# Expert down projections into a bank per tile, copied by ScalarE, in a layered attention and expert kernel

**Profile.** One profiled execution on the slowest core, in us unless ns is written; L12 is line 12 of the kernel. 1 busy time (PEld: TensorE's weight loads), 2 busy tenths in 40 slices (PEclk: granted clock), 3 DMA queues, 4 the chain that ended last, 5 costly groups with the idle time before them and its releaser, 6 DMA issues. The chain is left out here.

```text
span 2750.2 us, 49953 instructions
## 1 busy us (share of the span) xinstructions
PE 2310.0 (84%) x19922; PEld 1246.2 (45%) x19922; DVE 1634.5 (59%) x3487; ACT 1432.4 (52%) x2129; POOL 627.0 (23%) x549
## 2 busy tenths in 40 slices
PE   3378888888898999999998898988878788997884
PEld 2011132123232243335534455555768755676874
DVE  5799998999983033316404853645657656563653
ACT  1067766766668978886684355343312144443221
POOL 4110000011011021113303213232351344332422
PEclk7599999999999999999999999999989988899997
DMA  5620000001010021122411215142474533255663
GB/s 139 212 82 14 14 25 13 14 25 43 22 30 22 18 56 44 30 64 65 101 34 52 61 48 141 42 137 83 120 219 140 164 92 99 81 144 149 195 187 116
DMA packets 167518, 229.47 MB, mean 83 GB/s; under 512 B 21608, under 2 KB 91760, under 8 KB 167160
## 3 DMA queue, kind: packets, MB, share of 16 engines
q1 hardware_dynamic: 154936, 207.39, 26.4%
q0 software_dynamic: 8192, 16.79, 2.1%
q10 hardware_dynamic: 4160, 2.10, 0.3%
HBM read 151.81 MB, written 74.95 MB: 82 GB/s over the span
## 5 line engine op out<-in xcount | busy, mean ns | idle before, releaser
L1228 ACT ACTIVATE PT<-PS 128x1024 f32<-128x1024 f32 (+4 forms) x1216 | 1037.3, 913 | 524.4 <-PE PS L1055 501.8
L1432 DVE TENSOR_REDUCE MS<-PS 128x2 f32<-128x1024 f32 (+3 forms) x736 | 774.5, 1096 | 111.7 <-PE PS L1036 108.0
L1072 PE MATMUL PS<-PT,VA 128*9 128x512 f32 (+9 forms) x6720 | 566.5, 442 | 24.7 <-ACT PT L1228 22.1
L1055 PE MATMUL PS<-QO,KO 51*128 51x512 bf16 (+11 forms) x3360 | 447.9, 306 | 73.4 <-DVE MS L1432 40.4
L1036 PE MATMUL PS<-KO,QO 48*128 48x512 bf16 (+3 forms) x1984 | 298.1, 327 | 82.7 <-DVE MS L1432 58.2
L1055 PEld LDWEIGHTS PS<-QO,KO 51*128 51x128 bf16 (+4 forms) x3360 | 152.8, 94 | 419.8 <-ACT PT L1228 139.1
L1121 PE MATMUL PS<-SG,WB 128*128 128x128 f32 x2208 | 296.3, 289 | 34.2 <-DMA WB<-in_mW 27.5
L1250 ACT ACTIVATE HM<-PS 128x384 f32<-128x384 f32 x184 | 90.1, 490 | 434.4 <-PE PS L1121 434.4
L1121 PEld LDWEIGHTS PS<-SG,WB 128*128 128x128 f32 x2208 | 278.5, 204 | 42.2 <-DMA WB<-in_mW 32.5
L1036 PEld LDWEIGHTS PS<-KO,QO 48*128 48x128 bf16 (+1 forms) x1984 | 111.3, 97 | 351.1 <-DVE MS L1432 164.7
L1461 DVE RECIPROCAL RC<-PS 128x16 f32<-128x16 f32 x144 | 36.2, 251 | 356.8 <-PE PS L1082 356.2
(11 more groups left out here) (175 smaller groups left out, 2516.4 us busy)
## 6 DMA issues: line engine op xcount, KB each, us to landing
WB<-in_mW SPq DMA_DIRECT2D x184, 384.0 KB, 3.7
scr_o<-OB SPq DMA_DIRECT2D x40, 256.0 KB, 2.8
PT<-scr_y SPq DMA_DIRECT2D x16, 512.0 KB, 4.7
KO<-scr_k_full SPq DMA_DIRECT2D x32, 204.0 KB
scr_k_full<-PQ SPq DMA_DIRECT2D x24, 256.0 KB
scr_q_full<-PQ SPq DMA_DIRECT2D x24, 256.0 KB
QO<-scr_q_full SPq DMA_DIRECT2D x32, 192.0 KB
scr_q_causal<-PQ SPq DMA_DIRECT2D x24, 256.0 KB
```

Of the source, the lines that this page charges most:

```text
L1055: p = mm(pb[0:kn, h2, at:at + tn], k[:, k0:k0 + kn], q[:, t0:t0 + tn], start=not masked, stop=True, skip_group_check=masked)
L1072: p = mm(bank[32 * h:32 * h + D + 1, c0:c0 + tn], va[0:kn, :], pt[0:kn, h % 2, at:at + tn], start=s["first"] and j == 0, stop=s["last"] an ...
L1228: e = activation(pt[0:r, :, a:b], ps[0:r, :, a:b], ACT.Exp, scale=s["A"].scale)
L1432: v.tensor_reduce(to, got, AX.X, ALU.max).then_inc(S["top"], 1)
```

**Starting point.**

| | before |
|---|---|
| median of 3 runs | 2750.03 us (2747.05 to 2750.08) |
| profiled execution, its own time | 2752.02 us |
| its span | 2750.2 us |
| PE busy | 2310.0 us (84%) |
| PEld busy (weight loads, beside PE) | 1246.2 us (45%) |
| DVE busy | 1634.5 us (59%) |
| ACT busy | 1432.4 us (52%) |
| POOL busy | 627.0 us (23%) |
| mean granted clock of TensorE | 0.931 of full speed |

**Computes.**

```python
def _L1_ffn_ref(x, gate_w, rms_w, W1, W2, W3):     # 8 experts, top 2, 128 -> 352 -> 128
    y = _rmsnorm(x, rms_w)
    logits = jnp.einsum('bsd,ed->bse', y, gate_w)
    vals, idx = jax.lax.top_k(logits, K)
    w = jax.nn.softmax(vals, axis=-1)
    w_full = jnp.einsum('bsk,bske->bse', w, jax.nn.one_hot(idx, E, dtype=x.dtype))
    up = jnp.einsum('bsd,end->bsen', y, W1)
    gate = jnp.einsum('bsd,end->bsen', y, W2)
    h = jax.nn.silu(up) * gate
    out = jnp.einsum('bsen,emn->bsem', h, W3)
    comb = jnp.einsum('bsem,bse->bsm', out, w_full)
    return x + comb
...
x = x + _L1_ffn_ref(x, ...)          # after the windowed attention
x = x + _L1_attn_b_ref(x, ...)       # the attention with sinks
x = x + _L1_ffn_ref(x, ...)
```

**Modification.** Every `down` takes one bank of RA for itself; when it is done, ScalarE copies the 128 columns to the tile's quarter of the group's SG buffer, the one that holds the group's turned tokens (the tile's own `up` has read that quarter by then), and the store reads SG. The group's hold on a bank of RP, the copy by VectorE and the use of OB fall away. SG and HM have three buffers instead of two. SG is given back only when the group's store has landed, not after its last `up`. The loads of weights are tied to the start of the group's SG and, within a group, of the load before them. The planner's HOP is 185 ns instead of 170, so the order of steps and the choice of buffers may differ anywhere in the kernel.

```diff
-HOP = 170.0
+HOP = 185.0
...
-    VA, O, QO, KO, PT, SG = Ring("VA", 3), ..., Ring("PT", 6), Ring("SG", 2)
-    MS, MT, RC, OB, HM, GA, RG, WB = ..., Ring("OB", 2), Ring("HM", 2), Ring("GA", 1), Ring("RG", 4), Ring("WB", 4)
+    VA, O, QO, KO, PT, SG = Ring("VA", 3), ..., Ring("PT", 6), Ring("SG", 3)
+    MS, MT, RC, OB, HM, GA, RG, WB = ..., Ring("OB", 2), Ring("HM", 3), Ring("GA", 1), Ring("RG", 4), Ring("WB", 4)
...
-                    group = dict(yt=s.use["yt"], ready=[s["slot_turn"]], up=[], po=None, rg=None)
+                    group = dict(yt=s.use["yt"], ready=[s["slot_turn"]], up=[], rows=[], rg=None)
                 wl = add("weights", [("sp", 2 * ISSUE, "")], dict(slots=slots), dict(wb=WB), leaves=dict(WB=int(t % GROUP == 0)), t=t, b=b,
-                         po=group["po"], dmas=lambda s: [("w_in%s" % s.use["wb"].i, 1, 2500, 1400)])
+                         yt=group["yt"], behind=wb if t % GROUP else None, dmas=lambda s: [("w_in%s" % s.use["wb"].i, 1, 2500, 1400)])
                 wb = wl.use["wb"]
                 s = add("up", [("pe", 1340, "up_mm"), ("act", on_act(DW), "up_tanh"), ("dve", 1150, "gated")],
-                        dict(src=group["ready"], w=[wl["dma"]], before=group["up"][-1:]),
-                        dict(bank=RB, hm=HM, po=RP) if t % GROUP == 0 else dict(bank=RB, hm=HM), t=t, group=group, wb=wb)
-                group["po"] = s.use.get("po", group["po"])
+                        dict(src=group["ready"], w=[wl["dma"]], before=group["up"][-1:]), dict(bank=RB, hm=HM), t=t, group=group, wb=wb)
...
-                down = add("down", [("pe", 750, "down_mm")], dict(src=[s["gated"]], w=experts_in, slots=slots, before=[down["down_mm"]] if t % GROUP else []),
-                           dict(rg=RG) if t % GROUP == 0 else {}, hm=s.use["hm"], t=t, b=b, n=n, group=group)
+                down = add("down", [("pe", 750, "down_mm"), ("act", on_act(128), "rows")],
+                           dict(src=[s["gated"]], w=experts_in, slots=slots, before=[down["down_mm"]] if t % GROUP else []),
+                           dict(bank=RA) if t % GROUP else dict(bank=RA, rg=RG), hm=s.use["hm"], t=t, b=b, n=n, group=group)
...
+                group["rows"].append(down["rows"])
+                down.use["bank"].give(down["rows"])
                 s.use["hm"].give(down["down_mm"])
                 if t % GROUP == n - 1:
-                    group["yt"].give(*group["up"])
-                    s = add("rows", [("dve", on_dve(128 * n), "rows")], dict(src=[down["down_mm"]]), dict(ob=OB), po=group["po"], n=n)
-                    group["po"].give(s["rows"])
                     group["rg"].give(down["down_mm"])
-                    ob = s.use["ob"]
-                    s = add("rows_out", [("sp", ISSUE, "")], dict(rows=[s["rows"]]), b=b, ob=ob, t0=t + 1 - n, n=n,
-                            dmas=lambda s, ob=ob: [("rows_out%s" % ob.i, 1, 2200, 800)])
-                    ob.give(s["dma"])
+                    s = add("rows_out", [("sp", ISSUE, "")], dict(rows=group["rows"]), b=b, yt=group["yt"], t0=t + 1 - n, n=n,
+                            dmas=lambda s: [("rows_out%s" % s["yt"].i, 1, 2200, 800)])
+                    group["yt"].give(s["dma"])
...
-                w.wait_all(po.after)
+                w.wait_all(s.use["bank"].after)
                 for c in range(3):
-                    p = mm(RP[po.i][:, 128 * i:128 * i + 128], hm[:, 128 * c:128 * c + 128], W3[:, bass.ds(first + 128 * c, 128)],
+                    p = mm(RA[s.use["bank"].i][:, 0:128], hm[:, 128 * c:128 * c + 128], W3[:, bass.ds(first + 128 * c, 128)],
                            start=c == 0, stop=c == 2)
...
+            def down(s):      # ScalarE
+                at = 128 * (s["t"] % GROUP)
+                w.wait_ge("down_mm", s.signals["down_mm"].value)
+                activation(SG[s["group"]["yt"].i][:, at:at + 128], RA[s.use["bank"].i][:, 0:128], ACT.Copy).then_inc(S["rows"], 1)
...
-            def rows_(s):     # VectorE
-                n = 128 * s["n"]
-                w.wait_all(s.needs["src"])
-                w.wait_all(s.use["ob"].after)
-                v.tensor_copy(OB[s.use["ob"].i][:, 0:n], RP[s["po"].i][:, 0:n]).then_inc(S["rows"], 1)
...
-                              OB[s["ob"].i][:, 0:128 * n].rearrange("p (n c) -> p n c", c=128)).then_inc(S[s.signals["dma"].name], 16)
+                              SG[s["yt"].i][:, 0:128 * n].rearrange("p (n c) -> p n c", c=128)).then_inc(S[s.signals["dma"].name], 16)
```

More of the change, by code:

```diff
@@ L348, in streams @@
     XN, XT, HB, QK, TT, PQ = Ring("XN", 1), Ring("XT", 2), Ring("HB", 3), Ring("QK", 1), Ring("TT", 1), Ring("PQ", 1)
-    VA, O, QO, KO, PT, SG = Ring("VA", 3), Ring("O", 2), Ring("QO", 4), Ring("KO", 4), Ring("PT", 6), Ring("SG", 2)
-    MS, MT, RC, OB, HM, GA, RG, WB = Ring("MS", 1), Ring("MT", 1), Ring("RC", 2), Ring("OB", 2), Ring("HM", 2), Ring("GA", 1), Ring("RG", 4), Ring("WB", 4)
+    VA, O, QO, KO, PT, SG = Ring("VA", 3), Ring("O", 2), Ring("QO", 4), Ring("KO", 4), Ring("PT", 6), Ring("SG", 3)
+    MS, MT, RC, OB, HM, GA, RG, WB = Ring("MS", 1), Ring("MT", 1), Ring("RC", 2), Ring("OB", 2), Ring("HM", 3), Ring("GA", 1), Ring("RG", 4), Ring("WB", 4)
     weights, zeroed, ones_in, experts_in = given("c1", 0, 20000.0), [], [], []
@@ L716, in experts @@
             xn.give(*read, *placed)
-            rows_out, group, load, turns, down = [], None, None, [], None
+            rows_out, group, load, turns, down, wb = [], None, None, [], None, None
             for t in range(SLOT_TILES):
@@ L827, in program @@
         PT = [sb("PT%d" % i, [128, 1024]) for i in range(6)]
-        SG = [sb("SG%d" % i, [128, 512]) for i in range(2)]
+        SG = [sb("SG%d" % i, [128, 512]) for i in range(3)]
         MS = sb("MS0", [128, 32, 2])
@@ L838, in program @@
         NWK = T2[:, 0:640].rearrange("p (a k) -> p a k", a=4)
-        HM = [sb("HM%d" % i, [128, DW]) for i in range(2)]
+        HM = [sb("HM%d" % i, [128, DW]) for i in range(3)]
         W3, WB = sb("W3", [128, NEXP * DW]), [sb("WB%d" % i, [128, 2 * DW]) for i in range(4)]
@@ L1127, in down @@
                 group_, t = s["group"], s["t"]
-                i, hm, po = t % GROUP, HM[s["hm"].i], group_["po"]
+                i, hm = t % GROUP, HM[s["hm"].i]
                 w.wait_all(s.needs["w"])
@@ L1250, in up @@
                 activation(HM[s.use["hm"].i][:, :], RB[s.use["bank"].i][:, 0, 0:DW], ACT.Tanh, scale=0.5).then_inc(S["up_tanh"], 1)
+            def down(s):
+                at = 128 * (s["t"] % GROUP)
+                w.wait_ge("down_mm", s.signals["down_mm"].value)
+                activation(SG[s["group"]["yt"].i][:, at:at + 128], RA[s.use["bank"].i][:, 0:128], ACT.Copy).then_inc(S["rows"], 1)
             work = dict(turn=turn, squares=squares, mixed=mixed, widen=widen, q_global=q_global, latent=latent, k_padded=k_padded,
-                        scores=scores, out=out_, gate_exp=gate_exp, slot_turn=slot_turn, up=up)
+                        scores=scores, out=out_, gate_exp=gate_exp, slot_turn=slot_turn, up=up, down=down)
             for s in plan.order["act"]:
@@ L1562, in vector_program @@
                         qk_squares=qk_squares, qk_rstd=qk_rstd, qk_scaled=qk_scaled, top=top, tops=tops, tops_turn=tops_turn, divide=divide, route=route,
-                        ranks=ranks, gate_w=gate_w, up=up, rows=rows_, combine=combine, scaled_dirs=scaled_dirs, mbd=mbd)
+                        ranks=ranks, gate_w=gate_w, up=up, combine=combine, scaled_dirs=scaled_dirs, mbd=mbd)
             for s in plan.order["dve"]:
```

**Forecast.** The prediction took PE to set the pace in the expert layers, so only its waiting could be won: 2750 - 23 (third HM) + 5 (choice of bank) = 2732 us, with a range of 2700 to 2764 us.

**After the run.** The kernel now needs 4.0% less time.

| | before | after |
|---|---|---|
| median | 2749.96 us (10 runs) | 2642.07 us (9 runs, 2629.9 to 2648.3) |
| ratio to before, 95% interval | | 0.9601 [0.9581, 0.962] |
| profiled execution: its time, its span | 2752.02, 2750.2 us | 2646.18, 2643.1 us |
| mean granted clock of TensorE | 0.931 | 0.939 |

What follows compares the result with a forecast made beforehand.

Steps and rivals of the forecast that it cites:

- the freed accumulator and the new order of steps: In the expert layers, the released accumulator bank and the changed step order: counted as zero, with some spread.
- the main gain: At the down projections' wait for HM, a third HM takes away four tenths of 56.0 us, about 23 us.
- a rival: HM's waits come from DVE's order, so nothing is won; blocked pair adds waits; about 2770 us; slower had chance 0.24.
- ScalarE's copy: 184 added copies of 128 columns on ACT, about 0.36 us each, 66 us in all, counted as nothing.
- Fewer free pairs of banks for scores: A down takes bank 5, blocking the third pair; ten more score waits for an exp cost 5 us.
- the rival's price for the blocked pair of banks: At the score matmuls, some 45 more waits of 0.46 us from the blocked pair; slower had chance 0.24.

**Why the prediction was wrong.**

**The main cause is that the loads of weights no longer stand behind an accumulator bank.** Before, the planner could place the loads of tiles 2 to 4 of a group only once the group's first up projection had begun, and that up could begin only when one of two accumulator banks, which attention uses too, was free. The change cuts this chain in two places: it ties the loads to something else, and its first up needs no accumulator. With the tie of the loads alone changed, and banks, copies, buffers and HOP (the planner's time from one engine's signal to another's start) as before, the kernel took 2678.6 us, 72 us faster, and with HOP 185 it took 2660.7 us, 89 us faster, while HOP 185 by itself changed nothing (ratio 0.9995). With a third HM beside it the gain was 93 us at HOP 170 and 119 us at 185; the whole change gained 108.

**The step that failed: a part of the diff was left out of the sum.** The prediction went from the wait for HM to the buffer HM, and it put the freed accumulator and the new order of steps at zero. It never asked what the group's hold gated besides the down projections. PE had waited 0.6 us for the copy out of the accumulator, and that was taken to say that the hold was free. It says only that no instruction stood ready in line for the bank; the cost sat in the order in which the planner had laid out the instructions, and showed as waits for HM and for weights. The two zeros stood for 72 us by the tie of the loads alone.

**The planner says the same, and it needs no chip.** The planner in the kernel's source can be run by itself, and the last time in its plan can be read off. These are times of its simulation and not of the chip: it ends at 2677.7 us for the kernel before, which took 2750. Its gains stand beside the measured ones, in us:

| edit | plan | measured |
|---|---|---|
| third HM | 16 | 12 |
| banks, copy by ScalarE, third SG | 57 | 58 |
| loads | 59 | 72 |
| loads and third HM | 96 | 93 |
| all, HOP 170 | 73 | 71 |
| all, HOP 185 (the change) | 93 | 108 |

In the plan of the kernel before, the accumulator is the last thing that the first up waits for in 36 of 48 groups. If the first up's need for an accumulator alone is taken away in the planner (the group gets an imaginary bank of its own, the loads stay tied to the first up), the plan ends 88 us earlier; with the tie of the loads changed as well, 92. At ten values of HOP from 155 to 200 the first of these gains 53 to 88 us each time, and the second moves that by no more than 9 us either way. No run on the chip took that need away alone. The term that the prediction put at zero could have been estimated with the planner.

**The third HM was taken for the main gain.** The forecast gave it 23 us, four tenths of the 56 us that PE waited for HM (22.4 by its own sum). Alone it brought 12 us and left 45.7 us of that wait. By length, the 56.0 us were 45 waits under 2 us, 30.5 us together, and 6 longer ones, 25.5 us. Of the short ones 25 lie at a pair of downs behind two ups in a row. With the tie of the loads alone and two buffers, 2 of that kind were left and all short waits were 13.9 us; with the third buffer alone, 27 and 27.7 us. In the plan, with the third buffer alone, weights are the last thing that an up behind the first of its group waits for in 90 of 136 cases, and with the tie of the loads alone in 6. The forecast had named a rival, that the waits for HM come from VectorE's order and not from the number of buffers, so that nothing is won. For the long waits its first half holds in large part: 20.2 us of all waits for HM before had a combine in them. In the longest, VectorE stood 5.45 us for the gather of a combine that the planner had put ahead of the gating, while PE waited 6.28 us for HM:

```profile
2611.77 2.19 DVE L1547 SCALAR_TENSOR_TENSOR X<-PT,GW,X 128x128 f32<-128x128 f32 x8 [5.45 <-DMA PT<-scr_o,SL]
```

Its second half, that nothing is won, did not follow. The fastest kernel of all, loads and third HM at HOP 185 with 2630.5 us, still waits 31.0 us for HM, so the sum of this wait is a poor measure of what there is to gain. Once weights were there, the third HM was worth 21 to 30 us, near the forecast term.

**The headline part is another way to the same gain.** A bank per down with ScalarE's copy and a third SG, with loads still tied to the first up and two HM, gained 58 us; the first up then needs no accumulator. With the whole change and only the loads tied as before, the gain was 90 us of 108. The banks do not add to the loads: with loads and third HM there, adding the banks and the third SG made the kernel 22 us slower at HOP 170 by gains against before (ratios to before 0.966 [0.9636, 0.9683] without, 0.9749 [0.9729, 0.9769] with), and 11 us at HOP 185, where the intervals touch (0.9569 [0.9545, 0.9594] and 0.9601 [0.9581, 0.962]). Whether they cost anything beyond another order is open: in the planner, over the ten values of HOP, they move the end by between 14 us earlier and 23 us later. The bank, ScalarE's copy and the third SG were not tried apart.

**Costs that were forecast.** Fewer free pairs of banks for scores were put at 5 us. That wait of the score matmuls, for an exp, did rise, from 23.7 to 27.2 us, but not by the banks: it is 27.2 us in the kernel before with HOP 185 alone, and in the whole change with HOP 170 it is

```profile
PE PS L1052 <- ACT PT L1225: 22.9, 48, 1.1
```

So these waits show nothing of the 5 us. ScalarE's copy was put at 0.36 us and took 0.277, 51 us in all (source line of the copy after: ns min, median, max):

```profile
L1252 ACT ACTIVATE SG<-PS x184: 251/277/325, 1671.2 to 2610.9; 128x128 f32<-128x128 f32 x184
```

Nothing there bears out the rival's price for the blocked pair of banks, 45 more waits and 20 us. The Trainium skill, "ScalarE: Activation LUTs", under "What ACT_TABLE_LOAD costs", gives 186 ns and 0.833 ns for each element for an ACTIVATE with immediate scale and bias, as this copy is written, which makes an estimate of 0.293 us; the trace nearly agrees, with 0.277 us.

**A second-order gain that was not in the sum at all.** The same matmuls took 37 us less of PE's time. The mean up matmul took 289 ns before and 281 after, the mean down one 294 and 285, where the fastest of either took 272 or 273. Of the 3312 matmuls of up and down, 248 took more than 400 ns before and 85 after. Most of the 248 lie close behind a stop of PE of over 1.5 us. Near 2609 us in the kernel before, PE stood idle for 6.28 us; then its granted clock was down at 0.5 of full speed, which is the lower level of 1.2 GHz, and the twelve matmuls of two downs took 2.92 us together, where those of one down take 0.93 us at full clock even behind a short stop:

```profile
2615.74 2.92 PE L1138 MATMUL PS<-W,HM 128*128 x12 [6.28 <-DVE HM L1533]
```

```profile
2615.00:2617.50 2.50, 1.75 (x8) 1.76 (x9) 1.59 (x4) 0.00 (x0) 1.89 (x3) 0.50 0.76 165
...
2620.00:2670.00 50.00, 44.06 (x371) 41.89 (x370) 25.64 (x50) 12.60 (x25) 8.49 (x9) 1.00 0.68 198
```

In the second of these windows PE made only its short stops, and the clock stayed at 1.00. Such a long stop on PE was thus paid a second time, as slower matmuls. No run separates this from the rest of the 37 us.

**How large chance is here.** Another HOP moved the same kernel by 0, 16, 26 and 37 us. A difference of less than some 30 us between two planned orders says little of the part that was changed. The 72 and 89 us of the loads stand well above it, and the 58 us of the banks, tried at one value of HOP, too. The 11 and 22 us by which the banks are behind, the 12 us of the third HM alone and its 21 to 30 us behind the loads do not. In the planner, over the ten values of HOP, the loads alone gain 31 to 59 us, the banks alone 13 to 57, the third HM alone between a loss of 15 and a gain of 30.

**What to carry to other kernels.**

Where a planner or a scheduler fixes the order, list all that hangs on a hold before the hold is costed: here a resource with 0.6 us of named waits kept back the loads of three tiles in four, and untying them gave 72 to 89 us. Run the planner with the edit before a new order is put at zero, at several values of its constants: here its own end had the whole change at 93 us, where 108 were measured. When an engine waits for a result (HM), ask what else it could have run in that time and why that was not ready, before adding a buffer. And when a change is a bundle, run each part alone and one part taken out: parts that each gain 58 and 72 us may be the same gain.

**What the runs showed of the hardware.**

ScalarE's copy of 128 columns from PSUM took 0.277 us, where its tanh over 384 columns took 0.490. To have it empty a bank per tile is 51 us of busy time in a span of 2643 us, of which ScalarE is busy 56%.

TensorE's granted clock stayed at 1.00 over 50 us in which the engine was busy 44 us and made only short stops, and was at 0.50 in the 2.5 us around the end of a stop of 6.28 us.

The share of PE's weight loads followed the pace of tiles more closely than that of its matmuls: 76.6 us of 100 at 33 tiles, 94.2 at 44, a ratio of 1.23, against 80.5 and 95.8, a ratio of 1.19, for a pace 1.33 times as high. The Trainium skill, "Perfetto Trace Analysis", under "Identifying the Most-Contended Engine", holds the busy share of matmuls no good measure of how close TensorE is to its peak, and names that of weight loads as one to use instead; these two stretches agree, by a little.
